# Side-by-side sums of squares in the FFN norms, two weights dequantised later, and a reordered weight centring in an attention and FFN layer

**Profile.** One profiled execution on the slowest core, in us unless ns is written; L12 is line 12 of the kernel. 1 busy time (PEld: TensorE's weight loads), 2 busy tenths in 40 slices (PEclk: granted clock), 3 DMA queues, 4 the chain that ended last, 5 costly groups with the idle time before them and its releaser, 6 DMA issues.

```text
span 1327.8 us, 21264 instructions; the slowest of 8 cores (1317.6 to 1327.8 us)
## 1 busy us (share of the span) xinstructions
PE 1281.2 (96%) x6676; PEld 595.1 (45%) x6676; DVE 694.5 (52%) x1429; ACT 709.3 (53%) x1072; POOL 382.2 (29%) x304
## 2 busy tenths in 40 slices
PE   5998999998999999999999999999999999999998
PEld 2543444443444444444444444445544444444454
DVE  3236556542354656255653483677435524745775
ACT  3133136642212356437845884767688548846753
POOL 0222644566844537230000075001100000570010
PEclk9999999998999999999999999999999999999999
DMA  8986746898856536790101065017611010560023
GB/s 258 194 215 215 225 145 164 223 267 244 306 179 216 185 117 218 263 347 33 64 1 64 2 207 173 1 65 254 253 65 65 0 64 1 174 206 1 1 106 150
DMA packets 75516, 196.85 MB, mean 148 GB/s; under 512 B 10168, under 2 KB 18952, under 8 KB 72336
## 3 DMA queue, kind: packets, MB, share of 16 engines
q1 hardware_dynamic: 55664, 141.69, 33.4%
q0 software_dynamic: 19456, 53.62, 13.8%
q10 hardware_dynamic: 288, 0.19, 0.1%
HBM read 158.87 MB, written 46.17 MB: 154 GB/s over the span
## 4 chain that ended last, share of the span: by engine, by line
PE 74%; DMA 10%; ACT 5%; issue 4%; POOL 3%; DVE 2%; SPq 2%; DVEq 0%; ACTq 0%; POOLq 0%
PE ps L568 21%; PE ps L584 17%; PE ps L480 8%; PE ps L604 8%; PE ps L508 6%; PE ps L454 6%; DMA POOLT<-sc_t 4%; PE ps L542 3%; PE ps L442 2%; DMA weffs<-POOLT 2%; POOL POOLT L1267 1%; DMA POOLT<-xt 1%; ACT POOLT L1166 1%; DMA POOLT<-qw_t 1%; POOL POOLT L1284 1%
## 5 line engine op out<-in xcount | busy, mean ns | idle before, releaser
L568 PE MATMUL ps<-POOLT 128*128 128x512 bf16 x1536 | 361.1, 379 | 0.0
L568 PEld LDWEIGHTS ps<-POOLT 128*128 128x128 bf16 x1536 | 150.0, 98 | 178.0 <-issue 0.2
L584 PE MATMUL ps<-POOLT 128*128 128x512 bf16 x1024 | 223.0, 379 | 0.0
L1309 POOL TENSOR_TENSOR POOLT<-POOLT 128x512 f32<-128x512 f32 x64 | 88.9, 1415 | 353.7 <-DMA POOLT<-x1s 349.2
L881 DVE TENSOR_TENSOR POOLT<-POOLT 128x512 bf16<-128x512 bf16 x192 | 81.8, 426 | 199.3 <-ACT POOLT L1166 184.3
L1107 ACT ACTIVATE POOLT<-POOLT,CF 128x512 bf16<-128x512 bf16 x192 | 154.9, 808 | 43.9 <-DVE POOLT L863 43.0
L1166 ACT ACTIVATE POOLT<-ps,SM 128x512 bf16<-128x512 f32 x192 | 128.7, 679 | 83.8 <-PE ps L568 82.7
L584 PEld LDWEIGHTS ps<-POOLT 128*128 128x128 bf16 x1024 | 100.2, 98 | 120.8
L891 DVE SCALAR_TENSOR_TENSOR POOLT<-ps,SM,POOLT 128x512 f32<-128x512 f32 x128 | 96.1, 751 | 83.3 <-PE ps L584 82.9
L863 DVE TENSOR_TENSOR POOLT<-POOLT 128x512 bf16<-128x512 bf16 x192 | 135.1, 704 | 0.0
L508 PE MATMUL ps<-POOLT 128*128 128x512 bf16 (+3 forms) x640 | 126.5, 354 | 0.0
(11 more groups left out here) (125 smaller groups left out, 1419.7 us busy)
## 6 DMA issues: line engine op xcount, KB each, us to landing
POOLT<-qw_t SPq DMA_DIRECT2D x48, 512.0 KB, 5.3
POOLT<-sc_t SPq DMA_DIRECT2D x48, 512.0 KB, 6.4
POOLT<-weffs SPq DMA_DIRECT2D x24, 1024.0 KB, 7.6
POOLT<-xt SPq DMA_DIRECT2D x16, 1024.0 KB, 11.6
x1s<-POOLT POOLq DMA_DIRECT2D x16, 1024.0 KB, 8.0
POOLT<-x1s SPq DMA_DIRECT2D x8, 2048.0 KB, 11.3
POOLT<-x1s SPq DMA_DIRECT2D x64, 256.0 KB, 3.3
out<-POOLT POOLq DMA_DIRECT2D x28, 512.0 KB, 3.9
```

The source lines that it names most:

```text
L568: m = e.matmul(ps[b], FW[0][c][:, o * 128:(o + 1) * 128], FHB[t][c], start=c == 0, stop=c == EC - 1)
L584: m = e.matmul(ps[b], FW[1][c][:, o * 128:(o + 1) * 128], FY[t][c], start=c == 0, stop=c == EC - 1)
```

**Starting point.**

| | before |
|---|---|
| device time, median of 3 | 1331.95 us |
| the profiled execution | 1329.32 us, span 1327.8 us (slowest core) |
| spans of the 8 cores | 1317.6 to 1327.8 us |
| PE busy | 1281.2 us (96%), 6676 matmuls |
| DVE busy | 694.5 us (52%) |
| ACT busy | 709.3 us (53%) |
| POOL busy | 382.2 us (29%) |
| share of TensorE in the chain that ended last | 74%; DMA 10%, ACT 5% |
| mean granted clock of this core | 0.993 of full speed |

**Task.**

```python
x = _layernorm(x + attn(x))            # softmax over axis -2, scores masked where j > i
x = _layernorm(x + ffn(x))             # no gain or bias in these two norms

def _dequant(q, scale):
    return (q.astype(jnp.float32) / 7.5 - 1.0) * jnp.repeat(scale, 16, axis=1)

def _qlora_linear(x, q, scale, bias, la, lb):
    w = _dequant(q, scale)             # 1024 x 1024, six of them
    return einsum('btd,od->bto', x, w) + bias + einsum('btr,or->bto', einsum('btd,rd->btr', x, la), lb)

h = x                                  # ffn
for blk in range(3):
    y = _qlora_linear(h, weights 2 * blk)
    y = (y - mean(y)) * rsqrt(mean((y - mean(y)) ** 2) + 1e-5) * gamma + beta
    y = gelu(y)
    y = _qlora_linear(y, weights 2 * blk + 1)
    h = y + h
```

**Modification.**

- The sum of squares of a token tile is formed from 8 matmuls that produce 32 rows each instead of 128: four chunks at a time go to four neighbouring blocks of 32 output partitions of one PSUM bank, and the two halves of the tile accumulate there. The four partial sums are then joined: ScalarE copies the bank to bf16 (`FSH`), VectorE puts the high part in one row and the remainder in the next (`FSJ`), and one full matmul (`pe_join`) adds them over the partitions. The buffers of squares go from five to eight. The logarithm and exponential of `rstd` come three groups later, and the first GELU of a tile two groups later.
- Slabs 0 to 31 of the dequantisation are spread over the attention at 56 units instead of 38.2. Slabs 32 to 47, the last two weights, are moved into the first two FFN blocks of the first token group, one every five groups, in two buffer pairs of their own.
- The centring of Wv goes from between the third and the last chunk of H to one piece after each group of the last chunk.
- The residual splits of the third token tile (the low part, on VectorE) move from the first linear of the last block into the last linear.
- The loads of the later low-rank factors are issued after the first group of V instead of at the start.

Cut to its core (the calls of `background` on the other engines, with the waits and queues that go with them, are left out in part):

```diff
--- before.py
+++ after.py
@@ -108,15 +110,16 @@
 
 ROWS = (range(0, 6), range(6, 10), range(10, 16), ())
 NDQ = 48
+NDQA = 32
 
 
 def positions():
 
     num, scale_at, lora_at, end_at = {}, {}, {}, {}
     i, units = 16, 128.0
-    left = sorted([(240 + 38.2 * k, scale_at, k) for k in range(NDQ)] +
-                  [(279 + 38.2 * k, lora_at, k) for k in range(NDQ)] +
-                  [(289 + 38.2 * k, end_at, k) for k in range(NDQ)], key=lambda x: x[0])
+    left = sorted([(240 + 56 * k, scale_at, k) for k in range(NDQA)] +
+                  [(279 + 56 * k, lora_at, k) for k in range(NDQA)] +
+                  [(289 + 56 * k, end_at, k) for k in range(NDQA)], key=lambda x: x[0])
     for name, u in att_groups():
         i += 1
         units += u
@@ -128,6 +131,10 @@
             _, at, k = left.pop(0)
             at.setdefault(i, []).append(k)
     assert not left
+    for k in range(NDQA, NDQ):
+        first = i + 18 + 5 * (k - NDQA)
+        for at, behind in ((scale_at, 0), (lora_at, 6), (end_at, 7)):
+            at.setdefault(first + behind, []).append(k)
     return num, scale_at, lora_at, end_at
 
 
@@ -136,7 +143,7 @@
     at, ready, credit, left = {}, [], 0.0, list(range(32))
     for j in range(64):
         credit = min(credit + (0.75 if j < 32 else 1.0), 1.75)
-        while left and j >= 8 * (left[0] // 8) + 11:
+        while left and j >= 8 * (left[0] // 8) + 13:
             ready.append(left.pop(0))
         if ready and credit >= 1.0:
             credit -= 1.0
@@ -534,15 +548,25 @@
             stat_bank = {}
 
             def stat(g, n, j):
-                t, o = tiles[j]
-                if o == 0:
-                    stat_bank[t] = take("stat", g, n, t)
-                m0 = n_y1(g, n, t, o)
-                w.wait_ge(v_sq, m0)
-                e.matmul(ps[stat_bank[t]], ones_b, FSQ[(m0 - 1) % 5],
-                         start=o == 0, stop=o == EC - 1).then_inc(pe_stat, 1)
-                if o == EC - 1:
-                    give(stat_bank[t], a_fln, (g * 3 + n) * 4 + t + 1)
+
+                if j % 8 in (1, 5) and j > 1:
+                    t, half = (j - 2) // 8, (j - 2) % 8 // 4
+                    if half == 0:
+                        stat_bank[t] = take("stat", g, n, t)
+                    w.wait_ge(v_sq, n_y1(g, n, t, 4 * half + 3))
+                    for i in range(4):
+                        m = e.matmul(ps[stat_bank[t]][32 * i:32 * i + 32, :], two_b,
+                                     FSQ[4 * half + i], start=half == 0, stop=half == 1)
+                    m.then_inc(pe_stat, 1)
+                    if half == 1:
+                        give(stat_bank[t], v_sj, n_t(g, n, t))
+
+                if j % 8 == 4 and j > 8:
+                    t = j // 8 - 1
+                    b = take("join", g, n, t)
+                    w.wait_ge(v_sj, n_t(g, n, t))
+                    e.matmul(ps[b], ones_b, FSJ, start=True, stop=True).then_inc(pe_join, 1)
+                    give(b, a_fln, n_t(g, n, t))
 
             late = []
 
@@ -569,11 +593,10 @@
                                      start=c == 0, stop=c == EC - 1)
                     m.then_inc(pe_y1, 1)
                     give(b, a_y, n_y1(g, n, t, o))
-                    if g == 0 and n == 0:
-                        background(ffn0 + j)
+                    if g == 0 and n < 2:
+                        background(ffn0 + 64 * n + j)
                     late_outs()
-                    if j >= 2:
-                        stat(g, n, j - 2)
+                    stat(g, n, j)
 
             def second_linear(g, n):
                 for j, (t, o) in enumerate(tiles):
@@ -756,22 +781,23 @@
                         e.tensor_scalar(Hb[:, 4 * jc:4 * jc + 4, ft, :],
                                         bank["h", seq, jc, ft].rearrange("p (j t) -> p j t", t=128),
                                         1.0 / 32, col(S_U + ft), ALU.mult, ALU.add).then_inc(v_h, 1)
+                    if (seq, jc) == (0, 3):
+                        centre_wv(ft)
                     background(num["h", seq, jc, ft])
 
-            def centre_wv():
-                for c in range(EC):
-                    w.wait_ge(a_wvs, c + 1)
-                    e.tensor_scalar(col(S_ROW + 8 + c), col(S_ROW + c), 1.0 / E, None,
-                                    ALU.mult).then_inc(v_wvm, 1)
-                    w.wait_ge(v_wvm, c + 1)
-                    e.tensor_scalar(WV[c], VST[c], col(S_ROW + 8 + c), None,
-                                    ALU.subtract).then_inc(v_wv, 1)
+            def centre_wv(c):
+                w.wait_ge(a_wvs, c + 1)
+                e.tensor_scalar(col(S_ROW + 8 + c), col(S_ROW + c), 1.0 / E, None,
+                                ALU.mult).then_inc(v_wv, 1)
+                w.wait_ge(v_wv, 2 * c + 1)
+                e.tensor_scalar(WV[c], VST[c], col(S_ROW + 8 + c), None,
+                                ALU.subtract).then_inc(v_wv, 1)
 
             def centre_bv(seq):
                 w.wait_ge(a_bvs, seq + 1)
                 e.tensor_scalar(col(S_T + 27), col(S_T + 26), 1.0 / E, None,
-                                ALU.mult).then_inc(v_bvm, 1)
-                w.wait_ge(v_bvm, seq + 1)
+                                ALU.mult).then_inc(v_bv, 1)
+                w.wait_ge(v_bv, 2 * seq + 1)
                 e.tensor_scalar(BVC, BVC, col(S_T + 27), None, ALU.subtract).then_inc(v_bv, 1)
 
             def c_bias(seq):
@@ -867,20 +891,28 @@
                 w.wait_ge(pe_y1, n_y1(g, 2, t, 7))
                 e.tensor_tensor(FHB[t][o], FHs[t][o], FHI[t][o], ALU.subtract).then_inc(v_lo, 1)
 
+            def split_sums(g, n, t):
+                w.wait_ge(a_sh, n_t(g, n, t))
+                w.wait_ge(pe_join, n_t(g, n, t) - 1)
+                e.scalar_tensor_tensor(FSJ, FSH, low_f, bank["stat", g, n, t], ALU.mult,
+                                       ALU.add).then_inc(v_sj, 1)
+
             def first_linear(g, n):
                 for j, (t, o) in enumerate(tiles):
                     normalise(g, n, j)
-                    if n == 2 and t > 0:
+                    if n == 2 and t in (1, 2):
                         split_residual(g, t - 1, o)
                     m0 = n_y1(g, n, t, o)
                     w.wait_ge(a_y, m0)
-                    if m0 > 5:
-                        w.wait_ge(pe_stat, m0 - 5)
+                    if m0 > 8:
+                        w.wait_ge(pe_stat, (m0 - 9) // 4 + 1)
                     else:
                         w.wait_ge(pe_pv, 64)
-                    e.tensor_tensor(FSQ[(m0 - 1) % 5], FY[t][o], FY[t][o], ALU.mult).then_inc(v_sq, 1)
-                    if g == 0 and n == 0:
-                        background(ffn0 + j)
+                    e.tensor_tensor(FSQ[o], FY[t][o], FY[t][o], ALU.mult).then_inc(v_sq, 1)
+                    if o == 2 and t > 0:
+                        split_sums(g, n, t - 1)
+                    if g == 0 and n < 2:
+                        background(ffn0 + 64 * n + j)
 
             def second_linear(g, n):
                 wt = 2 * n + 1
@@ -908,8 +944,8 @@
                             ts, h = pair[k // 2], k % 2
                             j = 8 * t + 2 * ts + h
                             normalise(g, 2, 32 + j)
-                            if j < 8:
-                                split_residual(g, 3, j)
+                            if j < 16:
+                                split_residual(g, 2 + j // 8, j % 8)
                             nb = (g * 4 + t) * 8 + 2 * ts + h + 1
                             w.wait_ge(pe_y3, nb)
                             if pn == 16:
@@ -1107,11 +1144,17 @@
                     e.activation(FY[t][o], FY[t][o], AF.Gelu, bias=bet(n, o),
                                  scale=gam(n, o)).then_inc(a_gelu, 1)
 
+            def sums(g, n, t):
+                nth = n_t(g, n, t)
+                w.wait_ge(pe_stat, 2 * nth)
+                w.wait_ge(v_sj, nth - 1)
+                e.activation(FSH, bank["stat", g, n, t], AF.Copy, bias=0.0, scale=1.0).then_inc(a_sh, 1)
+
             def rstd(g, n, t):
-                nth = (g * 3 + n) * 4 + t + 1
-                w.wait_ge(pe_stat, n_y1(g, n, t, 7))
+                nth = n_t(g, n, t)
+                w.wait_ge(pe_join, nth)
                 w.wait_ge(v_norm, 8 * max(0, nth - 4))
-                e.activation(FRS[t], bank["stat", g, n, t], AF.Ln, bias=col(S_EPS),
+                e.activation(FRS[t], bank["join", g, n, t], AF.Ln, bias=col(S_EPS),
                              scale=1.0).then_inc(a_fln, 1)
                 w.wait_ge(a_fln, nth)
                 e.activation(FRS[t], FRS[t], AF.Exp, bias=0.0, scale=-0.5).then_inc(a_frs, 1)
@@ -1187,7 +1233,11 @@
                     else:
                         e.activation(FHB[t][o], FHs[t][o], AF.Copy, bias=0.0,
                                      scale=1.0).then_inc(a_hb, 1)
+                    if g == 0:
+                        background(ffn0 + 64 * n + 32 + j)
                     if j == 1:
```

(86 more changed lines are left out.)

63 lines of the change are left out of this document (29 added, 34 removed).

**Outcome.** New time over old: 0.9942, so faster.

The kernel after takes 1324.22 us (median of 4 runs, 1323.54 to 1325.49) against 1333.33 us before (4 runs in the same comparison, 1331.59 to 1334.82). The ratio is 0.9942, 95% interval 0.9924 to 0.9959. It is faster by 9.1 us; 34 us had been summed up and 32 us taken, and the time lies above the range that was given.

The account below looks back on a forecast made before the run. TensorE was taken to bound the kernel where the change acts, running without a gap in the FFN. Terms 25 + 3 + 3 + 5 - 2 = 34 us, rounded down to 32, gave 1300 us, range 1290 to 1312.

Parts of the forecast that it names:

- six blocks with the new sums, waits for squares included: FFN on TensorE: 41.4 us of matmuls removed, 16.2 us added, so 25 us shorter, plus 3 us of waits back.
- waits for squares: FFN: of 5.9 us in which TensorE waited for squares, about 3 us come back, since it waits per set.
- slabs under the first two FFN blocks: 16 slabs moved into the FFN: unchanged TensorE cost, short waits from VectorE and ScalarE pieces, 2 us lost.
- both last linears: Last linear of each token group in the FFN: no term of its own in the prediction's sum.
- attention: centring, thinner dequantisation: Attention: centring Wv in pieces frees H's eviction, 3 us; thinner dequantisation loosens the stretch 260 to 320 us, 5 us.
- the price of a set of four side-by-side matmuls: FFN sums: about 0.23 us per set, taken from the attention's bias row; 48 sets and 24 joins cost 16.2 us.
- The pieces may cause short waits, 2 us: FFN: VectorE's and ScalarE's pieces for the 16 moved slabs may cause short waits, 2 us lost.
- several groups of slack: FFN: the longer way to the reciprocal root (copy, split, join) is ready before the second linear needs it; no cost.
- The rival: First two FFN blocks: late VectorE and ScalarE lose 35 to 40 us, ending about 1338 us; chance of slower 0.02.

**Why the prediction was wrong.**

The direction was right and the size was not: 34 us were summed up and 32 us taken off the time (1300 us), and 9.1 us came (1324.2 us). The FFN, which was to become 26 us shorter, became 8.9 us longer. The main cause is the 16 slabs of dequantisation moved under it: they made the FFN 20.0 us longer (753.0 us; 733.0 us with the slabs put back in the attention), where 2 us had been put down. The other two are the price of the new sums and the last linears, in the table.

The slabs are the largest step that failed, but not a loss on the whole. What they cost the FFN they gave back in the attention, which took 25.4 us more with all slabs in it again, and the kernel with them put back took 1331.0 us, longer than 1324.2 us (ratios to the kernel before 0.9969 and 0.9942, whose intervals just overlap). So the rest of the change, which was to bring some 31 us, brought 2.6 us by itself. With the old sums alone put back the kernel took 1333.0 us, the time before the change (ratio 0.9993): neither part makes the gain without the other.

| step of the prediction | forecast, us | measured, us |
|---|---|---|
| six blocks with the new sums, waits for squares included | -28 | -19.6 with the slabs back in the attention |
| slabs under the first two FFN blocks | +2 | +20.0 |
| both last linears | 0 | +8.1 |
| attention: centring, thinner dequantisation | -8 | -17.2 |

**The sums.** That 192 full matmuls at 0.216 us would go was right. Of 5.9 us of waits for squares 3 us were to come back; with the slabs in the attention 4.0 us are left (core 1), none of them in an undisturbed block, which is 3.5 us shorter than before. The step that failed is the price of a set of four side-by-side matmuls. The prediction took 0.23 us, from a row of 32 of them that has no full matmul between its eight sets. A set alone between full matmuls cost 0.42 us in the trace after. The trace before held the same case, the four matmuls of the post-attention norm (L413):

```profile
577.42 1.89 PE L568 MATMUL ps<-POOLT 128*128 128x512 bf16 x8
579.24 0.44 PE L413 MATMUL ps<-POOLT,CB 128*32 128x512 bf16 x4
579.61 0.60 PE L568 MATMUL ps<-POOLT 128*128 128x512 bf16 x2
```

From 577.42 to 579.61 us are 2.19 us, less 1.73 us for the eight full ones: 0.46 us for the four. 48 sets at 0.19 us more are 9 us that did not come. The Trainium skill, TensorE: Matmul & The Clock Gate, The mechanism, gives the span of a pack as the duration of one matmul and about 4 ns for each further tile; worked out from that page, an estimate of about 0.23 us for a set. The trace does not agree for a set between full matmuls (0.42 us), and the measurement decides.

**The slabs in the FFN.** "The pieces may cause short waits, 2 us" is the step that failed most. With all else kept and the slabs back in the attention, the four linears that carry them took 60.95, 56.05, 59.08 and 56.04 us instead of 64.93, 62.48, 67.10 and 57.34 us. Three parts of the 20 us can be told:

- GpSimd's arithmetic slows VectorE, 8.6 us. With that arithmetic done on 8 of 1024 columns and all else kept the FFN took 744.4 instead of 753.0 us, and a square in the second block's first linear 424 instead of 760 ns. The Trainium skill, SBUF — State Buffer, Who interferes with whom, says that a VectorE instruction with two SBUF inputs contends with a GpSimd instruction that reads SBUF; the trace agrees, and it shows that the piece with one input in PSUM kept its 681 ns.
- The low-rank products came with the slabs. In the second block's first linear, without GpSimd's work, seven pairs made it 61.82 us with 0.37 us idle, against 59.09 us: 0.34 us a pair, some 5.4 us for 16. This only moves time from the attention, and had been counted as neutral, so that 14.6 us stand against the 2 us put down for waits.
- The rest, some 6 us, is late squares at the start of the second linear and what follows them. It stayed when GpSimd's work was left out, so it goes with the pieces of VectorE and ScalarE in the order of their programs. In that run's first block (core 1) ScalarE, behind the reciprocal root, waited 0.75 us for VectorE's mean of a slab and then spent 1.15 us on the slab's output, between the evictions of two chunks. The last square of the set started 8.55 us after the root's table load, and 7.28 us after it with the slabs back in the attention; that is 1.3 of the 2.02 us that TensorE waited here, and it did not wait at all there. No run took these pieces out.

How a slow square becomes a stall is seen in the kernel after, first linear of the second block, core 1 (timeline; start us, us, engine, line, operation, count, idle before):

```profile
727.13 2.54 POOL L1315 TENSOR_TENSOR POOLT<-POOLT 128x1024 f32<-128x1024 f32 x1 [0.21 <-POOL POOLT L1312]
727.38 2.57 DVE L911 TENSOR_TENSOR POOLT<-POOLT 128x512 bf16<-128x512 bf16 x1
...
731.07 0.68 DVE L887 TENSOR_TENSOR POOLT<-POOLT 128x512 bf16<-128x512 bf16 x1
...
731.85 0.82 ACT L1144 ACTIVATE POOLT<-POOLT,CF 128x512 bf16<-128x512 bf16 x1 [2.81 <-DVE POOLT L887]
732.68 1.28 ACT L1157 ACT_TABLE_LOAD   x1
...
736.07 0.93 DVE L911 TENSOR_TENSOR POOLT<-POOLT 128x512 bf16<-128x512 bf16 x1 [3.98 <-ACT POOLT L1210]
...
736.93 2.86 POOL L1315 TENSOR_TENSOR POOLT<-POOLT 128x1024 f32<-128x1024 f32 x1 [0.21 <-DMA POOLT<-sc_t]
737.52 2.56 DVE L911 TENSOR_TENSOR POOLT<-POOLT 128x512 bf16<-128x512 bf16 x1
...
740.60 0.41 DVE L911 TENSOR_TENSOR POOLT<-POOLT 128x512 bf16<-128x512 bf16 x1
...
741.16 0.40 PE L558 MATMUL ps<-POOLT,CB 128*32 128x512 bf16 x4 [3.20 <-DVE POOLT L911]
```

The same place without GpSimd's work:

```profile
719.35 0.81 ACT L1144 ACTIVATE POOLT<-POOLT,CF 128x512 bf16<-128x512 bf16 x1 [0.47 <-DVE POOLT L887]
...
728.03 0.40 PE L558 MATMUL ps<-POOLT,CB 128*32 128x512 bf16 x4 [0.22 <-DVE POOLT L911]
```

The square that does the damage is the one at 727.38 us, 13.8 us ahead of the set. It lasts 2.57 instead of some 0.42 us beside GpSimd's multiplication, so the product of the norm behind it (L887) is late and ScalarE idles 2.81 instead of 0.47 us. ScalarE carries these 2.3 us on through a table load, the reciprocal root, a second table load and the next evictions. The slower square at 736.07 us adds 0.5 us, and TensorE, which takes its instructions in order, stands 3.20 instead of 0.22 us in front of the set although the linear's own next matmuls are ready. The square at 737.52 us, as long as the first, costs some 0.1 us: the last square of the set had to wait for ScalarE's eviction anyway.

The clock adds to it. After a wait of 2.02 us in the run without GpSimd's slab work, 24 full matmuls took 6.7 us (621.79 to 628.50 us) instead of 5.2 us, so part of them ran at the lower of the two clock levels, 1.2 GHz; the stretch from 600 to 630 us had a granted clock of 0.94 in the kernel after and of 1.00 with the slabs back in the attention:

```profile
621.34 0.52 PE L558 MATMUL ps<-POOLT,CB 128*32 128x512 bf16 x4 [2.02 <-DVE POOLT L911]
621.79 6.87 PE L607 MATMUL ps<-POOLT 128*128 128x512 bf16 x24
628.50 0.38 PE L568 MATMUL ps<-POOLT,CB 128*128 128x512 bf16 x1
```

**The last linears.** They stood in no term of the sum: "several groups of slack" was read for the second linear and taken for all. They took 74.77 and 75.44 us instead of 70.98 and 71.12 us. There VectorE also does the statistics of the output norm and the splits, while the last tile is still being normalised. With 16 of the 32 splits left out for each group (the change had moved only 8 of them there) they took 72.55 and 72.71 us; with the old sums 73.1 us; with ScalarE's order turned, or the third tile's splits alone back in the first linear, they kept their length. So VectorE's load is shown to be part of it and the new sums another part; how much of the splits' part the change itself added is not shown. What holds the 1.6 us that remained without the 16 splits is open.

**The attention.** 8 us were forecast, 3 of them for the centring and 5 for the thinner dequantisation, and 17.2 us came. The centring was to free the eviction of H on which TensorE had waited 3.6 us. That wait went, but it was 3.6 us on core 1 only (0.8 to 1.8 us on the others), and V behind it now waits 0.5 to 0.7 us for the centring and 0.7 to 2.8 us for its own eviction. H became 1.6 us shorter and V 0.8 us longer: 0.8 us in place of 3. The attention behind V became 16.9 us shorter, about 5.4 us of it by the low-rank products that left, so thinner dequantisation is worth more than the one stretch from 260 to 320 us showed.

With all slabs back in it the attention took 582.0 us, 8.2 us more than before the change. All of it lies in V of the first sequence, 70.7 instead of 60.3 us, where TensorE waited 3.0 to 4.9 us for the centring of Wv and 3.0 to 4.7 us for one slab. So the centring in its new place holds TensorE up when the dequantisation is dense; whether the later loads of the low-rank factors hold up the slab was not tried. It also means that 9.6 of the 25.4 us between the two attentions lie in this one stretch (61.1 against 70.7 us).

**The rival** that was named, the FFN's helpers late in the first two blocks, was the right mechanism, met in part: late helpers cost 14.6 us there, not the 35 to 40 us that would have turned the sign, and they stood in the sum with 2 us.

**What to carry to other kernels.**

Work moved under a stage that TensorE bounds costs the time by which it makes the helpers late, besides its own: before calling the stage half idle, look for the engine on whose product TensorE waits in order, and for what slows that engine while it runs. Follow a stall back past the instruction that ended it, here by 13.8 us, to the first one that is longer than in an undisturbed block. Price small matmuls from a place where they stand alone between full ones, as they will in the new code. When the latest of several stages (here the last linear, with more work for VectorE than the others) has the same chain, read its slack by itself.

**What the runs showed of the hardware that was not expected.**

- Four matmuls side by side, 32 output rows each, cost 0.42 to 0.46 us between full matmuls, but 0.23 us each four in a row of 32.
- While GpSimd multiplied 128x1024 fp32 values, one VectorE bf16 product with two SBUF inputs lasted 2.57 us instead of 0.42 us; over the linear the mean was 760 instead of 424 ns.
- In the last linear a wait that was removed came back in the next release with the same sum (2.3 + 1.7 us became 4.0 us): a releaser that is named need not be the only thing in the way.
